# Cross-attention and eight expert layers: front reordered, V split in two portions, key operands copied by DMA, LN2 rows on ScalarE, Silu for 11 units

### Which function is being tuned?

```python
# x (8, 256, 128), context (8, 64, 64), 16 heads of 8; all in f32
def attn(q, k, v):
    qh, kh, vh = heads(q @ Wq + bq), heads(k @ Wk + bk), heads(v @ Wv + bv)
    a = softmax(einsum('bhqd,bhkd->bhqk', qh, kh) / sqrt(8))
    return merge(einsum('bhqk,bhkd->bhqd', a, vh)) @ Wo + bo
def ffn(h):                      # 8 experts, F = 512, all of them for every row
    return sum(silu(h @ Wg[e]) * (h @ Wu[e]) @ Wd[e] for e in range(8))
x = x + attn(layernorm(x), ctx, ctx)
x = x + ffn(layernorm(x))
```

### Which lines change?

In front, the order on all engines is new, most idle matmuls that only keep TensorE busy (`warm`) are gone, and V is computed and split in two portions, the first two batches ahead of the rest. The key operands of batches 2 to 7 are made by 12 DMA copies each on SyncE's queue, where GpSimd multiplied by a mask before. The rows of LN2 are made on ScalarE with a scale and a shift from GpSimd. Chunk 0 uses Silu for 11 units, then Tanh with the second VectorE pass; its exponentials are spread over four steps. The woven steps start one unit earlier (chunk 0) or two (later chunks), and the last ones are one step closer. Left out here are the bank numbers, the helpers that only change their index, and shorter moves in chunks.

```diff
-        v_sb = h32[:, 2, :].rearrange("p (b r d) -> p b r d", b=B, r=PAIRS)
+        v_sb = y_sb[0][:, :].rearrange("p (b r d) -> p b r d", b=B, r=PAIRS)
...
-        OFF = (3, 9)
-        LAST = 22
+        XT_BANK = (None, 6, SH_BANK, SH_BANK)
+        QC_BANK = (None, 6, SH_BANK, SH_BANK)
+        OFF = ((2, 8),) + ((1, 7),) * (NC - 1)
+        LAST = 21
+        SILU = OFF[0][0] + 9
...
+            rows(1)
             weights(0)
-            rows(1)
...
+            def key_operand(b):
+                i = b % 2
+                sp.wait_ge(s_st_ps, R * (b - 2) + R)
+                if b == CB:
+                    sp.wait_ge(s_kl, R)
+                for j in range(J):
+                    for a in range(3):
+                        rows = slice(32 * a + DH * j, 32 * a + DH * j + DH)
+                        sp.dma_start(k_op[i][rows, :, LK * j:LK * j + LK].bitcast(F32), k_rows[rows, :, b, :].bitcast(F32)).then_inc(s_kop[i], 16)
...
+                for b in range(CB * c, CB * c + CB):
+                    key_operand(b)
...
+            def second_key_operand(h):
+                pool.tensor_tensor(k_op[1][:, 2 * h:2 * h + 2, :].rearrange("p r (j k) -> p r j k", j=J),
+                                   k_rows[:, 2 * h:2 * h + 2, 1:2, :].bitcast(F32).to_broadcast([P, 2, J, LK]),
+                                   k_mask[:, :].unsqueeze(1).unsqueeze(3).to_broadcast([P, 2, J, LK]), ALU.mult).then_inc(s_kop[1], 1)
...
+                n = b % CB
+                pool.wait_ge(s_mv2, T * b + T)
+                pool.tensor_scalar(vare2[:, n, 0:T], mv2[:, n, :, 1], EPS, None, ALU.add).then_inc(s_ve2, 1)
+                pool.tensor_scalar(minus2[:, n, 0:T], mv2[:, n, :, 0], -1.0, None, ALU.mult).then_inc(s_ve2, 1)
+                pool.wait_ge(s_ve2, 2 * b + 2)
+                pool.tensor_tensor(rstd2[:, n, 0:T], vare2[:, n, 0:T], half_c[:, 0:T], ALU.pow).then_inc(s_rstd2, 1)
+                pool.wait_ge(s_rstd2, b + 1)
+                pool.tensor_tensor(shift2[:, n, 0:T], minus2[:, n, 0:T], rstd2[:, n, 0:T], ALU.mult).then_inc(s_sh2, 1)
+
+            def second_shift():
+                pool.tensor_scalar(minus1[:, :], mv[:, 4:8, 0], -1.0, None, ALU.mult).then_inc(s_ms1, 1)
+                pool.wait_ge(s_ms1, 1)
+                pool.wait_ge(s_rstd, 3)
+                pool.tensor_tensor(shift1[:, :], minus1[:, :], rstd[:, 4:8], ALU.mult).then_inc(s_sh1, 1)
...
+                if s == 18:
+                    root2(b)
...
+            pool.wait_ge(s_kop[0], J)
+            for h in range(2):
+                second_key_operand(h)
             for j in range(2):
                 pool.wait_ge(s_vsb, j + 1)
                 for a in range(2):
...
+                    value_parts(0, 0, CB, j, a)
             pool.wait_ge(s_v3, 4)
+            add_bo(0)
             for r in range(R):
                 prob_low(0, r)
-            add_bo(0)
             root(4, 8, 3)
+            second_shift()
             for r in range(R):
                 prob_low(1, r)
             root2(0)
             root2(1)
-            pool.wait_ge(s_kl, R)
-            pool.wait_ge(s_mask, 2)
-            for b in range(CB, 2 * CB):
-                for h in range(2):
-                    key_operand(b, h)
+            for j in range(2):
+                pool.wait_ge(s_vsb, j + 3)
+                for a in range(2):
+                    value_parts(1, CB, B, j, a)
+            pool.wait_ge(s_v3, 8)
             add_bo(1)
...
+            def rows2(b):
+                act.wait_ge(s_sh2, b + 1)
+                if b > 0:
+                    act.wait_ge(s_x2_ps, b)
+                for t in range(T):
+                    nc.scalar.activation(xn2[:, t, :], x1[:, b * T + t, :], ACT.Identity, scale=rstd2[:, b % CB, t:t + 1],
+                                         bias=shift2[:, b % CB, t:t + 1]).then_inc(s_xn2, 1)
...
+            act.wait_ge(s_bq, 64)
+            for r in range(R):
+                first_query_high(0, r)
             first_rows_T(1)
             for j in range(2):
-                values_copy(j)
-            act.wait_ge(s_bq, 64)
-            for r in range(R):
-                first_query_high(0, r)
-            for j in range(J):
-                second_key_operand(j)
+                first_values_copy(j)
...
+            rows2(0)
+            rows_T(1)
             rows_high(0)
-            rows_T(1)
+            for j in range(2):
+                values_copy(j)
             query_high(1)
             act.wait_ge(s_table, 1)
             nc.scalar.activation(silu_c[:, :], half_c[:, :], ACT.Silu).then_inc(s_table, 1)
+            rows2(1)
             act.wait_ge(s_fac, 1)
-            for m in range(3):
+            for m in range(2):
                 weight_high(m, 0)
             rows_high(1)
+            weight_high(2, 0)
...
-                if i < UN:
+                if i < SILU:
                     nc.scalar.activation(sg[i % 2][:, :], ps[:, u % 2, :], ACT.Silu, scale=fac[:, g, 7:8]).then_inc(s_sg, 1)
                 else:
                     nc.scalar.activation(sg[i % 2][:, :], ps[:, u % 2, :], ACT.Tanh, scale=fac[:, g, 0:1]).then_inc(s_sg, 1)
...
-                if c > 0 and 9 <= s < 13:
+                if 9 <= s < 13:
                     exps(b, s - 9, P_BANK[(s - 9) % 2])
                     high_part(b, s - 9)
-                if c == 0 and 10 <= s < 12:
-                    high_part(b, 2 * (s - 10))
-                    high_part(b, 2 * (s - 10) + 1)
...
-                    for b, s in pieces(c, k):
-                        if c == 0 and s == 9:
-                            all_exps(b)
...
-            second_shift()
             norm_out(0)
             weights_max(2)
             residual(0)
             norm2(0)
             weights_max(3)
-            rows2(0)
-            norm_out(1)
...
+            norm_out(1)
+            weights_top_all(0)
             residual(1)
             norm2(1)
             rows_low(0)
-            weights_top_all(0)
-            rows2(1)
+            factors(0)
             query_low(1)
-            factors(0)
...
-                if s == 16:
+                if s == 15:
                     norm_out(b)
-                if s == 18:
+                if s == 17:
                     residual(b)
                     norm2(b)
-                if s == 20:
-                    rows2(b)
...
-            for b in range(B):
-                mm = nc.tensor.matmul(ps[:, V0_BANK + b // 4, D * (b % 4):D * (b % 4) + D], ctxT[:, b, :, :].rearrange("p m k -> p (m k)"),
-                                      wv_sb[:, :], start=True, stop=True)
+            for b in range(CB):
+                mm = value_rows(b)
             mm.then_inc(s_v_ps, 1)
-            pe.wait_ge(s_kl0, 1)
-            warm(4, K0_BANK)
             pe.wait_ge(s_kop[0], J)
             for r in range(R):
-                if r == 1:
-                    pe.wait_ge(s_vsb, 2)
                 pe.wait_ge(s_ql, r + 1)
                 scores(0, r, S0_BANK[0][r])
-            pe.wait_ge(s_ql, R)
+            pe.wait_ge(s_kl0, 1)
             pe.wait_ge(s_xnT, 2)
             for r in range(R):
+                if r == R - 1:
+                    pe.wait_ge(s_vsb, 2)
                 first_queries(1, r)
-            pe.wait_ge(s_nm, 1)
-            warm(8, SH0_BANK[0][0])
             pe.wait_ge(s_nm, 2)
             maxima_T(0, MT0_BANK)
-            pe.wait_ge(s_kop[1], J)
-            for r in range(R):
-                pe.wait_ge(s_ql, R + r + 1)
+            pe.wait_ge(s_kop[1], 2)
+            for r in range(R):
+                pe.wait_ge(s_ql, R + (r + 1, R)[r // 2])
                 scores(1, r, S0_BANK[1][r])
             for r in range(R):
                 pe.wait_ge(s_nmT, r + 1)
                 if r >= 2:
                     pe.wait_ge(s_p, r - 1)
                 shifted(0, r, SH0_BANK[0][r])
-            warm(4, O_BANK[0])
             maxima_T(1, MT0_BANK)
-            pe.wait_ge(s_v3, 4)
             warm(8, O_BANK[0])
-            values(0)
-            for r in range(R):
+            for r in range(R):
+                if r == 2:
+                    pe.wait_ge(s_v3, 4)
+                    values(0)
                 pe.wait_ge(s_nmT, R + r + 1)
                 if r >= 2:
                     pe.wait_ge(s_p, R + r - 1)
                 shifted(1, r, SH0_BANK[1][r])
-            for r in range(R):
-                keys(r)
-            warm(4, O_BANK[1])
             pe.wait_ge(s_wo, 16)
             project(0)
-            warm(8, O_BANK[1])
+            for r in range(R):
+                keys(r)
+            values(1)
+            pe.wait_ge(s_p, 2 * R)
+            for b in range(CB, B):
+                mm = value_rows(b)
+            mm.then_inc(s_v_ps, 1)
+            pe.wait_ge(s_kl, 2)
+            rows_T(1)
             rows2_T(0)
-            values(1)
-            rows_T(1)
+            project(1)
             queries(1)
-            project(1)
-            pe.wait_ge(s_kl, 1)
```

(61 more changed lines are left out.)

139 lines of the change are left out of this document (64 added, 75 removed).

### What does the profiler show before the change?

One profiled execution on the slowest core, in us unless ns is written; L12 is line 12 of the kernel. 1 busy time (PEld: TensorE's weight loads), 2 busy tenths in 40 slices (PEclk: granted clock), 3 DMA queues, 4 the chain that ended last, 5 costly groups with the idle time before them and its releaser, 6 DMA issues.

```text
span 391.5 us, 6003 instructions
## 1 busy us (share of the span) xinstructions
PE 339.9 (87%) x2023; PEld 176.9 (45%) x2023; DVE 284.8 (73%) x475; ACT 246.8 (63%) x437; POOL 236.5 (60%) x236
## 2 busy tenths in 40 slices
PE   7867469889697799999889598999989989999994
PEld 6655343444253354545444343545444534444441
DVE  6796776986647696877747886877559967777772
ACT  3677326469889565558967155558967555666661
POOL 5885063343886976553989545464948455555552
PEclk9898957899899999999999799999999999999997
DMA  3990011000000001000000001000000000000000
GB/s 83 341 348 24 0 28 53 3 0 0 2 1 3 0 18 51 16 27 1 3 0 3 0 25 51 8 28 0 0 3 0 2 3 21 6 2 1 0 3 27
DMA packets 13715, 11.54 MB, mean 29 GB/s; under 512 B 2674, under 2 KB 11636, under 8 KB 13684
## 3 DMA queue, kind: packets, MB, share of 16 engines
q1 hardware_dynamic: 13684, 11.15, 9.5%
HBM read 7.74 MB, written 1.05 MB: 22 GB/s over the span
## 4 chain that ended last, share of the span: by engine, by line
PE 52%; POOL 16%; issue 12%; DVE 10%; ACT 8%; POOLq 0%; DVEq 0%; ACTq 0%
PE ps L1010 14%; PE ps L1011 13%; PE ps L1012 13%; POOL hl L363 7%; POOL p_lo L297 6%; PE ps L906 2%; PE ps L883 2%; DVE gated L775 2%; ACT sg L513 1%; POOL xn L280 1%; ACT q_op L434 1%; DVE xn L670 1%; PE ps L873 1%; PE ps L844 1%; DVE nmax L627 1%
## 5 line engine op out<-in xcount | busy, mean ns | idle before, releaser
L363 POOL TENSOR_TENSOR hl<-h,hh 128x512 f16<-128x512 f32 x128 | 150.0, 1173 | 118.4 <-ACT hh L519 118.2
L513 ACT ACTIVATE sg<-ps,fac 128x512 f32<-128x512 f32 x96 | 65.9, 687 | 62.3 <-PE ps L1012 62.0
L1010 PE MATMUL ps<-xh,w 128*128 128x512 f16 x256 | 99.1, 387 | 5.9 <-DVE xl L676 5.5
L775 DVE SCALAR_TENSOR_TENSOR gated<-sg,ps 128x512 f32<-128x512 f32 x96 | 65.8, 686 | 46.5 <-ACT sg L513 37.0
L1011 PE MATMUL ps<-xl,w 128*128 128x512 f16 x256 | 99.0, 387 | 0.0
L1012 PE MATMUL ps<-xh,w 128*128 128x512 f16 x256 | 98.6, 385 | 0.0
L519 ACT CAST hh<-h 128x512 f16<-128x512 f32 x128 | 78.3, 612 | 4.5 <-DVE h L779 2.4
L779 DVE SCALAR_TENSOR_TENSOR h<-ps,gated 128x512 f32<-128x512 f32 x96 | 66.4, 692 | 10.0
L1010 PE MATMUL ps<-hh,w 128*128 128x512 f16 x128 | 49.4, 386 | 10.0 <-ACT yA L525 5.0
L1011 PE MATMUL ps<-hl,w 128*128 128x512 f16 x128 | 49.0, 383 | 0.0
L1012 PE MATMUL ps<-hh,w 128*128 128x512 f16 x128 | 49.0, 383 | 0.0
(11 more groups left out here) (128 smaller groups left out, 411.8 us busy)
## 6 DMA issues: line engine op xcount, KB each, us to landing
w<-in_L_ffn_Wg SPq DMA_DIRECT2D x4, 512.0 KB, 8.2
w<-in_L_ffn_Wu SPq DMA_DIRECT2D x4, 512.0 KB, 8.6
w<-in_L_ffn_Wd SPq DMA_DIRECT2D x4, 512.0 KB, 9.4
q_op<-q_hi SPq DMA_DIRECT2D x48, 32.0 KB, 1.8
out_rows<-y_sb SPq DMA_DIRECT2D x4, 256.0 KB, 2.1
x_sb<-in_x SPq DMA_DIRECT2D x3, 256.0 KB, 6.8
q_op<-q_lo SPq DMA_DIRECT2D x24, 32.0 KB, 1.8
x_sb<-in_x SPq DMA_DIRECT2D x2, 128.0 KB, 2.4
```

The source lines that it names most:

```text
L363: pool.tensor_tensor(hl[i % 4][:, :], h32[:, i % 4, :], hh[i % 4][:, :], ALU.subtract).then_inc(s_hl, 1)
L513: nc.scalar.activation(sg[i % 2][:, :], ps[:, u % 2, :], ACT.Tanh, scale=fac[:, g, 0:1]).then_inc(s_sg, 1)
L775: nc.vector.scalar_tensor_tensor(out=gated[i % 2][:, :], in0=sg[i % 2][:, :], scalar=1.0, in1=ps[:, u % 2, :], op0=ALU.add, op1=ALU.mult). ...
L1010: nc.tensor.matmul(dst, w16[:, m, e, cols], hi, start=start, stop=False)
```

### How long did it take before?

| | before |
|---|---|
| median time, us | 395.96 |
| profiled execution, us | 393.27 |
| its span, us | 391.5 |
| mean granted TensorE clock | 0.951 |
| busy: TensorE / VectorE / ScalarE / GpSimd, us | 339.9 / 284.8 / 246.8 / 236.5 |
| chain that ended last: PE / POOL / issue / DVE / ACT | 52% / 16% / 12% / 10% / 8% |
| TensorE busy in 57 to 70 / 70 to 95 / 95 to 125 / 125 to 148 us | 10.57 / 22.45 / 23.86 / 19.50 |
| TensorE busy in 149 to 231 / 231 to 313 / 313 to 391 us | 74.08 / 78.37 / 71.19 |

### Did it help?

The kernel now needs 3.6% less time.

The changed kernel takes 381.46 us (median of 4, 379.54 to 383.26) against 395.88 us for the kernel before (395.11 to 396.07) measured beside it: 14.4 us less, a ratio of 0.9638 with a 95% interval of 0.9578 to 0.9699. The forecast was 387.5 us.

A forecast was written before the change was run, and what follows sets the result against it. The stretches that change were taken as bound by a chain through all engines ahead of the experts and, in chunk 0, whatever engine is late. Terms 1 + 4 + 3 + 0.5, 8.5 us off 396, gave 387.5 us, range 380.5 to 394.5.

The forecast's parts named there:

- The front: Ahead of the experts: first expert matmul near 52.5 us instead of 57.20, the values product running some 4 us earlier.
- The queue: SyncE's copies in front: 24 key copies delay the query copies, TensorE waits some 4 us, net front gain about 1.
- Chunk 0: First chunk: fewer table changes and no exponential bursts against 21 more VectorE passes; 4 us of TensorE's idle time back.
- Chunk 1: Second chunk: key operands off GpSimd and LN2 rows off VectorE return some 3 us.
- Chunk 2: Third chunk: returns less than 1 us, entered as 0.5 in the sum; the last chunk is unchanged.
- The rival way to a slower kernel: Copies start after 45 us, TensorE waits some 8, lower clock, VectorE paces chunk 0: about 399 us; slower 0.10.

### Why the kernel got faster, and where the prediction was off

The prediction gave 387.5 us, 8.5 us less than before, with a range of 380.5 to 394.5. The kernel takes 381.46 us, 14.4 us less. Direction and range held; the way there did not, and that the sum came within its range is in part luck: chunk 1 brought about three times its term and chunk 0 the opposite of its own. A unit below is one of the 128 portions of expert work, 32 to a chunk, counted through from 0; a trace's stretch from unit to unit goes by the start of the low half of h on GpSimd.

**The main cause** of the gain is the new order of the woven steps in chunks 1 and 2. Put alone into the kernel before (steps starting at units 1 and 7, LN1's rows spread, x + bo at unit 26) it took 385.24 us instead of 395.09, 9.9 us less of the 14.4. In the traces the time from unit 32 to the last goes from 226.6 us to 216.6 by it, and to 214.9 in the whole change. Most of that is one stop at units 52 to 56, which go from 17.4 us to 10.2 by the order alone and to 9.2 in the whole change. No run put the old order back into the kernel after.

By the medians 4.6 us are left for everything else, and there large parts stand against each other. The two traces that this document compares show none of it: unit 2 comes 2.0 us earlier, units 2 to 32 take 94.1 us instead of 90.4, so unit 32 comes 1.7 us later than before. But that trace of the kernel before has a short front. In four more traces with the same front the first expert matmul started 1.3 to 5.2 us later than in it, and against the middle one of the five (60.56 us) the new front (46.86 in the middle one of five) gains 13.7 us and not 10.7. Undone alone from the kernel after, the activation part was worth 6.9 us by the medians (388.31); the keys off GpSimd were worth 5.1 us (383.67 against 378.6 with the LN2 rows on VectorE in both); the front starts the experts 10.7 us earlier in the two traces. Against them stand 10.4 us of waiting for the copies' queue and 7.8 us in units 2 to 10. These overlap and are not a sum.

**The front.** Forecast: first expert matmul at about 52.5 us instead of 57.20. It came at 46.46; the shorter order in front was worth 10.7 us, over twice the 4.7 forecast. The base of 57.20 was itself the earliest of five traces of that front. The values product placed ahead of the LN2 rows was read rightly. Sized too low was the rest: the first exponentials run at 17.98 us instead of 21.88, since the V copy and the second key operand no longer stand on ScalarE ahead of them, and the first high half of the second batch comes at 26.37 us instead of 32.12, since two shifted scores now precede the first values product. Both reasons are read from the traces; no run undid them.

**The queue.** Forecast: 24 key copies ahead of the query copies, some 4 us of waiting, a net gain of 1 us in front. The mechanism was right and the wait too small: 10.44 us. The copies began earlier than thought (35.19 us) but take 0.73 us each, not 0.61 (the query copies follow each other at 0.63), so the scores came at 61.87 us while TensorE was ready at 51.4. With key and query copies of each batch alternating, and nothing else changed, the wait fell to 1.63 us and the kernel to 374.06 us, although TensorE then waited 3.94 us for the second batch's query copies. So the change as made still gives 7.4 us away by the medians, about 4 by the ratios to the kernel before, in one order of a queue. Net, unit 2 came 2.0 us earlier in the two traces.

**Chunk 0.** Forecast: 4 us back. This step failed in its sign: units 2 to 32 took 94.1 us instead of 90.4. In three more traces with the new chunk 0 they took 90.8 to 94.5 us, in four more with the old one 89.2 to 91.0. The activation part itself did gain: without it (Silu for all of chunk 0, exponentials in bursts) these units took 97.6 us and the kernel 6.9 us more by the medians. VectorE didn't set the pace: from 95 to 125 us it is busy 25.20 of 30 us, and TensorE still rose from 23.86 to 26.46. What the forecast missed is a loss of 7.8 us in units 2 to 10. There TensorE waits 1.9 and 3.2 us for the weight maxima of the second four experts, which VectorE finishes at unit 9, where TensorE now asks for them in the same unit instead of one later (the kernel before had one such wait, of 1.68 us). Timeline of the kernel after, 78 to 92 us, and its busy time from unit 2 to unit 10 (us, then PE, PEld, DVE, ACT, POOL busy, granted clock, DMA share, GB/s):

```profile
86.34 0.58 PE L954 MATMUL ps<-wmaxd,ones 3*128 3x3 f32 x2 [3.20 <-DVE wmaxd L754]
```

```profile
65.30:97.20 31.90, 25.42 (x103) 11.90 (x102) 23.17 (x38) 17.50 (x31) 9.87 (x9) 0.84 0.03 7
```

The kernel before had in the same units:

```profile
67.30:91.50 24.20, 20.43 (x92) 9.94 (x92) 21.27 (x35) 15.18 (x28) 10.28 (x10) 0.93 0.02 4
```

TensorE's work is longer there by 5.0 us of busy time at a granted clock of 0.84 instead of 0.93, and its idle time by 2.7. Not all of that is slowness: with the steps starting a unit earlier, 103 matmuls fall in these units and not 92. In the trace with the LN2 rows back on VectorE the same 103 took 22.35 us at a clock of 0.94, so some 1.9 of the 5.0 us are work that came from later units and 3.1 the clock. That the waits cause the slow units is read from the trace; no run moved them.

**Chunk 1.** Forecast: 3 us, because the stretch had 7.9 us of idle TensorE and the key operands leave GpSimd, the LN2 rows VectorE. This is the step that failed most, in size and in reason: units 32 to 88, chunk 1 among them, took 9.2 us less. The idle time was no spread of small waits of which one takes a share. More than half was one stop, of which TensorE waited 4.35 us: a VectorE instruction of 0.33 us on LN2's rows took 5.5 us, until GpSimd's five instructions without a gap were through, and TensorE then ran at the lower of its two clocks for 6.8 us. Units 52 to 56 are 8.2 us shorter without it, where the traces differ by 10.0. And the reason given was not the one that counts. On the kernel before, the LN2 rows moved to ScalarE alone gave 2.4 us (392.48), the key operands of batches 4 to 7 moved alone 2.6 us (392.16), x + bo three units later alone 0.9 us (394.15); the order of steps as a whole gave 9.9 (385.24), with the rows on VectorE and the keys on GpSimd. From unit 32 to the last the traces give 5.2, 3.2 and 2.7 us for the three single moves and 10.0 for the order, so there the rows count for more than in the whole time; what takes it back isn't settled. On the kernel after, the rows put back on VectorE cost nothing (378.6 us, ratio 0.9622 against 0.9638). Keys or x + bo moved away shortened GpSimd's row, and the stop with it (3.5 us behind three instructions, 4.3 behind four); the rows moved took VectorE out of it; the new order ended it with both engines' work unchanged. Why it ended is open, see the last section. The prediction read the change of steps by a unit as a detail of the schedule and gave it no term of the sum; it was the largest term.

The Trainium skill, page "SBUF — State Buffer", section "Who interferes with whom", states that VectorE in a two-port mode, as `tensor_scalar` from SBUF to SBUF can enter it, and GpSimd take a shared pair of ports as an exclusive lock for a whole instruction. With that rule the trace agrees in that each held row instruction of VectorE ends 0.08 to 0.09 us after the end of a GpSimd instruction (one of 1.06 us behind a key operand of 1.04, one of 1.16 behind a low half of 1.15). The stop goes beyond it: there VectorE was held by five instructions and not by one.

**Chunk 2 and the sum.** Forecast under 1 us; it was 2.5 us, all in units 88 to 96. In the two traces the terms 1, 4, 3 and 0.5 came out at 2.0, -3.7, 9.2 and 2.5. The order of steps alone gives it too (15.9 us against 18.6 in the kernel before).

**The rival way to a slower kernel** named copies that start after 45 us, a wait of 8 us, a lower clock behind it, and VectorE at the pace of chunk 0, for 399 us. The copies started at 35.19 us, yet the wait and the clock came (10.44 us; the granted clock was 0.5, the lower of its two levels, from 55.2 to 65.4 us), and were paid for by the front's 10.7 us; VectorE did not set the pace.

### What carries over to other kernels?

Read idle time stop by stop, not as a share of a stretch: of 7.9 us of idle in 82, 4.35 were one stop, and what is won is the whole stop with the lower clock behind it, 8.2 us in four units. When work moves to a DMA queue, write down the queue's schedule with the measured time of one issue, and put each copy ahead by when its reader needs it; here the order of two groups of copies was worth 4 to 7.4 us. In a woven schedule a shift of two units can be worth more than moving the work to another engine: it brought 9.9 us, where moving the LN2 rows or the key operands to another engine or queue brought 2.4 and 2.6. And compare a stretch in several traces before taking its length as a base: the same front took 57.20 to 62.35 us.

### What did the runs show of the hardware?

A float32 `tensor_scalar` of VectorE from SBUF to SBUF takes 0.33 us by itself and 1.05 to 1.3 us when it starts just behind one GpSimd instruction of about that length, also where GpSimd's next one follows without a gap. In three traces with the old steps (the kernel before, with the keys moved, with x + bo moved) one such instruction each, always batch 4's first row, was held until GpSimd had nothing left to do: 5.5, 3.5 and 4.3 us, behind five, three and four instructions. The other 69 of the 72 such instructions woven into the units of six traces took at most 1.3 us, one of them, at 134.6 us of the kernel before, behind a key operand and ahead of a low half like the held one. What decides between one instruction and the whole row is open, and no run here was made for it. The same rows on ScalarE took 0.48 us each every time.

A copy of 8 partitions in SBUF, with 32 runs of 256 bytes, held SyncE's queue for 0.73 us; one of 32 partitions with 1 KB each, four times as much data, for 0.63 us. So the number of bytes did not set this time; what in the shape of the copies does was not measured.

Exp and Tanh followed each other with no table load between them. The kernel after has one load behind the front, at 94.1 us, and it came with the first exponential: the first Tanh ran at 93.40 us, right behind the last Silu and ahead of the load. In the kernel before, Tanh also ran from 154.44 us on, and the load came at 182.14 with the first exponential of that chunk. Timeline of the kernel after, 93 to 96 us:

```profile
93.40 0.69 ACT L561 ACTIVATE sg<-ps,fac 128x512 f32<-128x512 f32 x1 [1.04 <-PE ps L1030]
94.11 1.28 ACT L485 ACT_TABLE_LOAD   x1
95.40 0.60 ACT L485 ACTIVATE prob<-ps 128x512 f32<-128x512 f32 x1
```

The Trainium skill, page "ScalarE: Activation LUTs", section "Table sets: the hidden batching unit", lists tanh in the set of exp, and the trace agrees. Its section "What ACT_TABLE_LOAD costs" puts the load at about 1283 ns, as here, and a switch with its drain at about 2.66 us; here the time from the end of the instruction ahead of the load to the start of the one behind it was 1.31 us. With the bursts ScalarE had five loads behind the front, with the change one: four less, 5.1 us. The activation part was worth 6.9 us by the medians; how much of that is the loads and how much the bursts themselves was not taken apart.
